# Rope attention: heads in 32 partitions of their own, score products in row pairs without masks, maxima added to the queries

## The diff under test

The scores and the transposed scores are computed head by head. Each head has 32 partitions of its own, 24 for its high and low parts and a 25th (ones against the maximum in the queries, minus ones in the keys, both written once to `turned`). A product takes 24 or 25 rows and 128 columns; two neighbours of the list use different row blocks and different PSUM banks. The masks on GpSimd and the copies of maxima on ScalarE go; VectorE adds the turned maxima to a copy of the queries for both units of a group (`with_maxima`). The loop runs three units deeper. `turned` is written in three transfers per block and read in four. GpSimd makes all low parts but two, and clears the query buffer once. The order of the heads is undone in the rows of the output weights. The grouped attention hands its output over in quarters instead of halves, and its inputs move to a buffer of their own (`BF`).

```diff
+ROWS = 3 * HD + 1
...
-        turned = nc.dram_tensor("turned", [8, P, 2, H], F32, kind="Internal").ap()
+        turned = nc.dram_tensor("turned", [8, 4 * GL, ROWS, H], F32, kind="Internal").ap()
...
         q_aug = r(8 * T).rearrange("p (g t) -> p g t", g=8)
-        k_msk = r(4 * 1024).rearrange("p (n g j t) -> p n g j t", n=4, g=2, j=4)
+        rw_raw = BF[:, 8 * T - RW:8 * T]
+        q_aug_now = r(2 * GL * S)
+        q_cur = q_aug_now.rearrange("p (s g t) -> p s g t", s=2, g=GL)
+        row_const = q_aug_now[:, 0:H]
+        K_all = BR[:].rearrange("p (g t) -> p g t", g=8)
         rw_hi_t, rw_lo_t = r(RW), r(RW)
+        gqa_in = BF
...
+        def head_rows(v, x, rows):
+
+            at = 32 * (2 * v + x)
+            return slice(at, at + rows)
...
+            sp.wait_ge(s_row, 1)
+            for t in range(8):
+                at = 0 if rot_place(t)[0] == "k" else 32
+                sp.dma_start(turned[t, :, ROWS - 1, :], f32(row_const[at:at + 4 * GL, :])).then_inc(s_one, 16)
...
-                def write(t):
+                def write_hi(t):
+                    sp.wait_ge(rp_hi, 8 * a + t + 1)
+                    for s in (0, 2 if rot_place(t)[0] == "k" else 1):
+                        sp.dma_start(turned[t, :, HD * s:HD * s + HD, :], f32(rot[:, t % 4, 0])
+                                     ).then_inc(rp_wr[t % 2], 16)
+
+                def write_lo(t):
                     low, n = low_parts(t)
+                    s = 1 if rot_place(t)[0] == "k" else 2
                     sp.wait_ge(low, 4 * a + n)
-                    sp.dma_start(turned[t], f32(rot[:, t % 4])).then_inc(rp_wr[t % 2], 16)
+                    sp.dma_start(turned[t, :, HD * s:HD * s + HD, :], f32(rot[:, t % 4, 1])
+                                 ).then_inc(rp_wr[t % 2], 16)
 
                 def read(t):
                     side, u, m = rot_place(t)
-                    dst, arrived, parts = (K_all, k_in, (0, 0, 1)) if side == "k" else (f32(q_aug), q_in, (0, 1, 0))
-                    sp.wait_ge(rp_wr[t % 2], 16 * (4 * a + t // 2 + 1))
-                    for s, part in enumerate(parts):
-                        sp.dma_start(dst[32 * s:32 * s + 32, GL * m:GL * m + GL, half(u)],
-                                     turned[t, :, part, :].rearrange("(g r) t -> r g t", g=GL)
-                                     ).then_inc(arrived[u][m], 16)
-
-                write(0)
+                    if t == 0:
+                        sp.wait_ge(s_one, 8 * 16)
+                    if t == 2:
+                        sp.wait_ge(s_clear, 1)
+                    dst, arrived = (K_all, k_in) if side == "k" else (q_aug, q_in)
+                    sp.wait_ge(rp_wr[t % 2], 48 * (4 * a + t // 2 + 1))
+                    for j in range(4):
+                        sp.dma_start(f32(dst[32 * j:32 * j + ROWS, GL * m:GL * m + GL, half(u)]),
+                                     turned[t].rearrange("(g j) r t -> j r g t", j=4)[j]).then_inc(arrived[u][m], 16)
+
+                write_hi(0)
+                write_lo(0)
+                write_hi(1)
                 read(0)
-                write(1)
-                write(2)
+                write_lo(1)
+                write_hi(2)
+                write_lo(2)
                 read(1)
                 read(2)
-                for t in range(3, 8):
-                    write(t)
+                write_hi(3)
+                write_lo(3)
+                read(3)
+                write_hi(4)
+                for t in range(4, 8):
+                    write_lo(t)
+                    if t < 7:
+                        write_hi(t + 1)
                     read(t)
...
+                if a == 0:
+                    pool.memset(f32(q_aug), 0.0).then_inc(s_clear, 1)
+                pool.memset(row_max, 0.0)
...
-                masked(UNITS * a)
-                masked(UNITS * a + 1)
-                add(4)
-                rest(4)
-                masked(UNITS * a + 2)
-                add(5)
-                rest(5)
-                for i in range(3, UNITS):
-                    masked(UNITS * a + i)
-                    if i in (3, 5):
-                        add(6 + i // 5)
+                for t in range(4, 8):
+                    add(t)
+                    rest(t)
...
                 def score(w_):
                     b, c, v = unit(w_)
-                    pe.wait_ge(km, w_ + 1)
                     wait_from_1(pe, at_mx, w_)
-                    for g in range(2):
-                        mm = pe.matmul(PS[:, g, :], q_aug[0:96, GL * c + 2 * v + g, b * S:b * S + S],
-                                       k_msk[0:96, w_ % 4, g].rearrange("p j t -> p (j t)"), start=True, stop=True)
+                    for g in range(GL):
+                        for x in range(2):
+                            rows = head_rows(v, x, 3 * HD)
+                            mm = pe.matmul(PS[:, x, g * S:g * S + S], q_aug[rows, GL * c + g, b * S:b * S + S],
+                                           K_all[rows, GL * c + g, b * S:b * S + S], start=True, stop=True)
                     mm.then_inc(lg_mm, 1)
 
-                def max_turn(w_):
-                    pe.wait_ge(at_mx, w_ + 1)
-                    wait_from_1(pe, mt_ok, w_)
-                    for g in range(2):
-                        tr = pe.transpose(PS[0:4, 7, g * P:g * P + P], row_max[:, w_ % 2, 4 * g:4 * g + 4], ident[:])
+                def max_turn(n):
+                    pe.wait_ge(at_mx, 2 * n + 2)
+                    wait_from_1(pe, mt_ok, n)
+                    for g in range(GL):
+                        tr = pe.transpose(PS[:, 7, g * P:g * P + P], row_max[:, n % 2, g, :], ident[:])
                     tr.then_inc(mt_mm, 1)
 
                 def score_t(w_):
                     b, c, v = unit(w_)
-                    pe.wait_ge(mt_ok, w_ + 1)
-                    for g in range(2):
-                        wait_from_1(pe, at_exp, 2 * w_ - 1 + g)
-                        for j in range(4):
-                            mm = pe.matmul(PS[:, 2 + g, j * P:j * P + P], k_msk[0:100, w_ % 4, g, j, :],
-                                           q_aug[0:100, GL * c + 2 * v + g, b * S:b * S + S], start=True, stop=True)
-                        mm.then_inc(st_mm, 1)
+                    pe.wait_ge(mt_ok, w_ // 2 + 1)
+                    wait_from_1(pe, at_exp, 2 * w_)
+                    for g in range(GL):
+                        for x in range(2):
+                            rows = head_rows(v, x, ROWS)
+                            mm = pe.matmul(PS[:, 2 + x, g * S:g * S + S], K_all[rows, GL * c + g, b * S:b * S + S],
+                                           q_cur[rows, w_ // 2 % 2, g, :], start=True, stop=True)
+                            if g == GL - 1:
+                                mm.then_inc(st_mm, 1)
 
                 def weigh(w_):
                     b, c, v = unit(w_)
                     if v == 0:
                         wait_from_1(pe, o_ev, w_ // 2)
-                    for g in range(2):
-                        pe.wait_ge(at_exp, 2 * w_ + g + 1)
-                        for j in range(4):
-                            n = 2 * v + g
-                            at = 9 * (HEADS * b + 16 * c + 4 * n + j)
+                    pe.wait_ge(at_exp, 2 * w_ + 2)
+                    for g in range(GL):
+                        for x in range(2):
+                            j, n = 2 * (g % 2) + x, 2 * v + g // 2
+                            at = 9 * (HEADS * b + 16 * c + 4 * g + 2 * v + x)
                             mm = pe.matmul(PS[32 * j:32 * j + 32, 4, n * S:n * S + S], v9[:, at:at + 32],
-                                           pT[:, w_ % 2, 4 * g + j, :], start=True, stop=True)
+                                           pT[:, w_ % 2, 4 * x + g, :], start=True, stop=True)
                     mm.then_inc(at_av, 1)
...
-                for i in range(UNITS + 1):
+                for i in range(UNITS + 4):
+                    if i < UNITS and i % 8 == 0:
+                        b, c, v = unit(i)
+                        pe.wait_ge(k_in[b // 4][c], 64 * (a + 1))
+                        pe.wait_ge(q_in[b // 4][c], 64 * (a + 1))
                     if i == 1:
-                        pe.wait_ge(k_one, 4 * (a + 1))
                         pe.wait_ge(v_one, a + 1)
                         pe.wait_ge(v_ev, 4 * (a + 1))
-                    if i < UNITS and i % 8 == 0:
-                        b, c, v = unit(i)
-                        pe.wait_ge(q_in[b // 4][c], 48 * (a + 1))
+                    if i == 5:
+                        pe.wait_ge(rp_mul, 8 * (a + 1))
                     if i < UNITS:
                         score(w0 + i)
-                    if i >= 1:
-                        max_turn(w0 + i - 1)
-                    if i >= 2:
-                        weigh(w0 + i - 2)
-                    if i % 2 == 0 and i >= 4:
-                        o_back(n0 + i // 2 - 2)
-                    if i >= 1:
```

(130 more changed lines are left out.)

31 lines of the change are left out of this document (7 added, 24 removed).

## The computation

```python
def xattn(x, ctx, pos, Wq, Wkv, Wout, bout):          # 32 heads of 8 features
    q = rope((x @ Wq).reshape(b, n, 32, 8), pos)
    k, v = jnp.split(ctx @ Wkv, 2, axis=-1)           # k: rope too
    logits = jnp.einsum('bqhd,bkhd->bhqk', q, k) / np.sqrt(8)
    w = softmax(logits, axis=-1)
    return jnp.einsum('bhqk,bkhd->bqhd', w, v).reshape(b, n, 256) @ Wout + bout
...
x = x + xattn(layernorm(x), ctx, ...)                 # layers 0, 2, 3
x = x + ffn(layernorm(x), ...)
```

## Where the time went without the edit

| what | value |
|---|---|
| time, median of 3 runs (lowest to highest) | 1284.23 us (1284.16 to 1292.14) |
| the profiled execution: its own time, its span | 1288.41 us, 1286.6 us |
| busy share PE, PEld, DVE, ACT, POOL | 88%, 70%, 55%, 44%, 52% |
| PE busy from 100 to 150 us, granted clock | 50.00 of 50.00 us, 1.00 |
| the masks on POOL (L538), all 96 | 184.3 us busy, 1921 ns each |
| the maxima on DVE (L1595), all 96 | 117.5 us busy, 1224 ns each |
| writes to `turned`, each | 512 KB, 24 of them, 4.8 us to landing |
| reads from `turned`, each | 256 KB, 72 of them, 4.4 to 4.5 us to landing |
| wait of L1394 (grouped attention) for DVE L1866, 280 to 520 us | 7.1 us |

### Profiler output for the unedited kernel

How to read it: one execution, slowest core, us unless ns; L and a number is a source line. 1 busy time by engine, 2 the same in 40 slices (tenths; PEclk the granted TensorE clock), 3 DMA queues, 4 the chain that set the end, 5 groups by cost and what they waited for, 6 DMA issues and landing times.

```text
span 1286.6 us, 19489 instructions
## 1 busy us (share of the span) xinstructions
PE 1126.5 (88%) x7164; PEld 905.4 (70%) x7164; DVE 705.0 (55%) x1156; ACT 569.3 (44%) x1032; POOL 662.7 (52%) x453
## 2 busy tenths in 40 slices
PE   3799989999789999965887699989879989999997
PEld 3577758888677888754775567767657766888886
DVE  3566543333458787787896655544546564233323
ACT  4367543333344344322222457643346754333333
POOL 1577224666334445433787567414267722666664
PEclk8899989999989999986898999989999999999999
DMA  3740013444201110010000550031073011333332
GB/s 94 197 132 2 19 43 86 115 114 114 90 21 44 55 33 33 13 37 0 1 1 1 151 162 16 2 95 41 17 205 108 2 34 48 115 108 106 107 107 78
DMA packets 42025, 88.32 MB, mean 69 GB/s; under 512 B 6976, under 2 KB 14144, under 8 KB 41696
## 3 DMA queue, kind: packets, MB, share of 16 engines
q1 hardware_dynamic: 41952, 87.33, 23.4%
HBM read 73.55 MB, written 13.76 MB: 68 GB/s over the span
## 4 chain that ended last, share of the span: by engine, by line
PE 72%; DVE 15%; POOL 5%; ACT 4%; issue 2%; DMA 0%; POOLq 0%; SPq 0%; DVEq 0%; ACTq 0%
PE PS L371 16%; PE PS L373 15%; PE PS L372 15%; PE PS L1129 7%; PE PS L1142 4%; PE PS L1112 3%; PE PS L1394 2%; PE PS L1150 2%; PE PS L1120 2%; DVE AF L340 1%; POOL AR L538 1%; POOL AF L523 1%; PE PS L1367 1%; DVE AR L1755 1%; DVE AF L341 1%
## 5 line engine op out<-in xcount | busy, mean ns | idle before, releaser
L371 PE MATMUL PS<-h_hi_t,AR 128*128 128x512 f32 x560 | 223.9, 400 | 18.0 <-ACT AF L767 11.7
L372 PE MATMUL PS<-h_lo_t,AR 128*128 128x512 f32 x560 | 221.3, 395 | 0.0
L373 PE MATMUL PS<-h_hi_t,AR 128*128 128x512 f32 x560 | 221.0, 395 | 0.0
L574 POOL TENSOR_TENSOR AR<-AF,AR 128x256 fp32r<-128x256 f32 (+1 forms) x122 | 129.2, 1060 | 177.3 <-ACT AR L839 145.7
L1732 DVE TENSOR_TENSOR AF<-AF,PS 128x512 f32<-128x512 f32 x98 | 67.4, 688 | 268.4 <-ACT AF L854 267.9
L538 POOL TENSOR_TENSOR AR<-AF,col 96x1024 fp32r<-96x1024 f32 x96 | 184.3, 1921 | 54.4 <-PE PS L1129 54.4
L581 POOL TENSOR_TENSOR AF<-AF 128x512 f32<-128x512 f32 x78 | 129.7, 1663 | 133.9 <-DVE AF L1732 124.2
L854 ACT ACTIVATE AF<-PS 128x512 f32<-128x512 f32 x106 | 63.6, 600 | 256.1 <-PE PS L373 256.1
L1595 DVE TENSOR_REDUCE AF<-PS 128x8 f32<-128x1024 f32 x96 | 117.5, 1224 | 88.2 <-PE PS L1112 88.1
L371 PEld LDWEIGHTS PS<-h_hi_t,AR 128*128 128x128 f32 x560 | 107.1, 191 | 44.5 <-ACT AF L767 13.0
L371 PE MATMUL PS<-AR 128*128 128x512 f32 x308 | 127.4, 414 | 7.6 <-POOL AR L574 4.9
(11 more groups left out here) (214 smaller groups left out, 2076.0 us busy)
## 6 DMA issues: line engine op xcount, KB each, us to landing
AF<-in_ffn_w SPq DMA_DIRECT2D x53, 256.0 KB, 4.1
AF<-cw_tab SPq DMA_DIRECT2D x52, 256.0 KB, 3.9
turned<-AF SPq DMA_DIRECT2D x24, 512.0 KB, 4.8
AF<-turned SPq DMA_DIRECT2D x36, 256.0 KB, 4.4
AR<-turned SPq DMA_DIRECT2D x36, 256.0 KB, 4.5
AF<-in_ffn_w SPq DMA_DIRECT2D x53, 128.0 KB, 2.0
AF<-in_gqa_w SPq DMA_DIRECT2D x8, 640.0 KB, 4.7
AF<-in_ffn_w SPq DMA_DIRECT2D x8, 384.0 KB, 3.1
```

The source lines that it names most:

```text
L371: pe.matmul(dst, wh, mh, start=start and i == 0, stop=False)
L372: pe.matmul(dst, wh, ml, start=False, stop=False)
L373: last = pe.matmul(dst, wl, mh, start=False, stop=stop and i == len(sides) - 1)
L574: pool.tensor_tensor(w_lo_t[:, s, part], src, f32(w_hi_t[:, s, part]), ALU.subtract).then_inc(lo, 1)
```

## Expected

TensorE was taken to bound the steady attention, with VectorE becoming a co-limit; 1284 - 36 (pace) - 18 (starts) + 6 (drain) - 4 (grouped attention) = 1232, put at 1237 us for hand-overs, 8 times in 10 within 1210 to 1272.

## On the chip

The kernel now needs 11.3% more time.

The changed kernel is slower: 1432.63 us (median of 4 runs, 1429.08 to 1435.89) against 1285.70 us (4 runs) of the kernel before, a ratio of 1.113 with a 95% interval of 1.108 to 1.118.

The account below looks back on a forecast made before the run.

Parts of the forecast that it names:

- The step that failed: Steady attention loop: TensorE needs some 1.9 to 2.1 us a unit, 2.2 us with hand-overs instead of 2.58, 36 us saved.
- Row pairs: Score products in different row blocks overlap: sixteen take 16 x 0.14 / 2 = 1.1 us a unit instead of 1.79.
- The stated way to be slower: Row pairs run one after the other: sixteen products take 2.2 us instead of 1.79, 1307 us; slower by over 1% 0.10.
- The rival of the idle gap: Experiments' rival: TensorE's clock falls while it idles ahead of the first scores, waiting for transfers, and nothing brings it back.
- VectorE as co-limit: Unit loop: VectorE keeps the 1.22 us maximum, gains a 0.69 us addition every two units, and needs 2.0 us a unit.
- The start of a stage: Rope stages: masks leaving GpSimd save 6 us a stage, 18 in all, less 2 us a stage for the pipeline's drain.
- The grouped attention: Handing over the grouped attention in quarters gives some 4 us.
- The 12 us net: Starts of the three rope stages: 18 us saved, less 6 us for a pipeline that drains over more units.
- the forecast gain of some 48 us: Three rope stages: 36 us from the steady pace, and 18 us less 6 us from the stages' starts.

## Looking back

### Why the prediction was wrong

**The main cause.** The time went into TensorE's clock. In the unit loops the granted clock was 0.50 (1.2 GHz) instead of 1.00 (2.4 GHz), in all three rope stages, while TensorE was busy for 50.00 of 50.00 us in the middle of each. It fell because the products use 24 and 25 of the array's 128 rows: with nothing changed in the old kernel but these row counts, it took 1527.57 us instead of 1284.37, at 0.50 and 5.21 us a unit, twice its 2.58 us, and the clock fell from 1.00 between 80 and 82 us of it while TensorE was busy for 2.00 of 2 us. The other way round, the changed kernel with the same products on all 128 rows went to 1.00 and from 1432.63 to 1326.95 us.

**The step that failed.** The prediction took the duration of a product from the trace before, halved it for the overlap of row pairs, and came to 1.9 to 2.1 us of TensorE and 2.2 us a unit. Those durations had been read at a clock of 1.00, and it did not ask whether products on a quarter of the rows would keep it. Measured were 3.99 us a unit. In the first stage, 32 x (3.99 - 2.58) = 45 us of the 46.2 us lost are this pace; three stages make some 135 of the 147 us.

**Row pairs do overlap.** That halves the time of a product, the prediction said, and this term was nearly right. With three full products more in each unit, which held the clock at 1.00, a small product took 0.083 us of busy time; 0.07 was forecast, and 0.138 is what one on 128 rows takes. In every second unit the overlap went further than forecast: sixteen products on all four row blocks were through in 0.62 us, hardly later than eight on two (0.59 us). For the loop at full clock there are three estimates: 3.06 us less the 0.89 us of the three products, 2.17 us; and 3.99 us scaled by the two paces of one kernel at the two clocks, 3.99 x 2.76 / 4.97 = 2.22 us (scores on 128 rows) and 3.99 x 2.87 / 4.92 = 2.33 us (one full product a unit). They lie about the 2.2 us forecast; no run had the changed loop itself at a steady 1.00. The Trainium skill, "TensorE: Matmul & The Clock Gate", Part 3, says that small products in different row groups run at the same time; this case's trace agrees, with 0.083 us against 0.138.

**The stated way to be slower** was that pairs run one after the other, 1307 us. That isn't what happened; the loss came through the clock, which the prediction nowhere had. Its price was right, though: with all products on 128 rows, where none can pair, a unit took 2.98 us, 0.40 more than before, and 0.41 had been forecast.

**The rival of the idle gap.** Ahead of the first scores TensorE does idle, and the clock does drop there. That does not hold it down: with a burst of sixteen full products put before each loop the clock was 1.00 at its start, fell, was 1.00 again from 83 to 86 us, fell to 0.52 from 86 to 89 us with TensorE busy throughout, and stayed at 0.50; the kernel took 1444.60 us. In the old kernel with its rows cut, every transfer and wait was the old one, and the clock fell all the same.

**VectorE as co-limit.** VectorE was to need 2.0 us a unit and so to limit the loop beside TensorE. The new addition takes 0.69 us, as forecast, but in a unit of 3.99 us VectorE is busy for 23.4 of 50 us and limits nothing.

**The start of a stage.** Forecast were 6 us less a stage for the masks that leave GpSimd, and 2 us more for a deeper pipeline. What the first stage takes beside 32 units at its steady pace was 149.35 - 32 x 2.58 = 67 us before and 195.53 - 32 x 3.99 = 68 us after: nothing was gained. The low clock of the loop is not the reason: with all products on 128 rows, the loop at 1.00 and the update at 163.62 us, it was 163.62 - 32 x 2.98 = 68 us too. The first scores start 5 us later (58.6 instead of 53.6 us), with 12.21 us of the queries' transfer ahead of them in the chain, though the first row maximum comes only 0.75 us later (59.87 instead of 59.12 us). The longer way through memory is the likely reason, but no run shows it by itself. The later stages lost more: from the first residual update of the feed-forward ahead to their own, the second took 178.0 instead of 127.7 us and the third 181.8 instead of 127.0, 5 and 10 us beyond the 45 us of the pace. Why they differ was not tried.

**The grouped attention** was to gain 4 us by handing over quarters. It takes 610.8 - 388.0 = 222.8 us instead of 568.9 - 342.2 = 226.7, 3.9 us less. Its inputs moved to another buffer too, and the two were not tried apart.

**What is left at full clock.** Taking 0.89 us x 96 off the 1361.92 us of the kernel with three full products a unit leaves an estimate of 1276 us, close to the 1284 to 1290 us of the kernel before. That kernel also spends 75 us of its first stage beside the loop's pace, 8 more than before, so the estimate may be too high. By the pace alone, 2.17 to 2.33 us a unit instead of 2.58 are 24 to 39 us less in 96 units. The 12 us net that the stages' starts were to give did not come at either clock (68 us in the first stage of the changed kernel and of the one with all products on 128 rows, 67 before). So part of the forecast gain of some 48 us would have been missed at full clock too; how much stays open.

### What to carry to other kernels

Cutting products down to few rows so that they overlap can cost more than it saves: read the granted clock beside the busy time of TensorE, and where a loop is bound by TensorE and would be left with mostly small-row products, price it at both clocks before it is built. A cheap test is to cut the rows alone in the old kernel and to look at the clock; here that one edit showed the whole effect. Where the clock has fallen, products on all rows can be faster than narrow ones, although the added rows do no useful work: here a unit took 2.98 us instead of 3.99.

### What the runs showed of the hardware

- TensorE's clock depends on more than its busy time: with products on 24 and 25 rows it was 0.50 over 150.00 busy of 150 us, with products on 96 and 100, or on 128 rows, 1.00 over 50.00 of 50 us. Row counts between 25 and 96 were not tried. The Trainium skill, "TensorE: Matmul & The Clock Gate", Part 1, says that the gate is set by how busy the engine has recently been and does not speak of rows. By that the changed loop would have run at 1.00; the measurement decides.
- Zeros in the keys do not pull the clock down. In the kernel before, a head's masked keys are zero in three of four rows (24 of 96 and 25 of 100 are not), and its loop ran at 1.00; the changed kernel's products leave those rows out, and it ran at 0.50.
- The same instructions can run at either clock. With only the scores on 128 rows, the loop of the second rope stage ran at 1.00 and 2.76 us a unit, those of the first and third at 0.50 and 4.97 us, in one execution. With one full product more a unit, the third loop ran at 1.00 for some 75 us and then fell to 0.50, with TensorE busy for 4.90 to 5.00 of every 5 us on both sides. What decides between the two stays open.
- Half the clock does not double a loop's pace in each case: the kernel before with its rows cut was 2.02 times slower a unit, that with the scores on 128 rows 4.97 / 2.76 = 1.80 times.
